# Low parts of the split operands in the edge stage: subtraction on VectorE in place of a TensorE product and a ScalarE copy

**Profile.** How to read it: one execution, slowest core, us unless ns; L and a number is a source line. 1 busy time by engine, 2 the same in 40 slices (tenths; PEclk the granted TensorE clock), 3 DMA queues, 4 the chain that set the end, 5 groups by cost and what they waited for, 6 DMA issues and landing times.

```text
span 224.3 us, 3338 instructions
## 1 busy us (share of the span) xinstructions
PE 202.6 (90%) x1147; PEld 159.9 (71%) x1147; DVE 154.4 (69%) x340; ACT 96.3 (43%) x233; POOL 36.9 (16%) x67
## 2 busy tenths in 40 slices
PE   3305969999999999899999999999999999999993
PEld 1205857777777767788888888778886788876882
DVE  7979896999999993342424997769925986353322
ACT  3559697999998721232321001143222630132100
POOL 6647000000000000799000000292000000000000
PEclk9999979999999999999999999999999999999999
DMA  5930060000000600004000000000000002200022
GB/s 180 391 80 0 4 188 0 0 3 0 1 3 1 180 10 1 4 22 165 0 3 0 0 1 0 0 3 0 0 0 0 3 0 94 94 3 0 1 94 94
DMA packets 5969, 9.11 MB, mean 41 GB/s; under 512 B 1344, under 2 KB 1728, under 8 KB 5952
## 3 DMA queue, kind: packets, MB, share of 16 engines
q1 hardware_dynamic: 5808, 8.83, 11.6%
q10 hardware_dynamic: 144, 0.07, 0.1%
HBM read 6.80 MB, written 2.10 MB: 40 GB/s over the span
## 4 chain that ended last, share of the span: by engine, by line
PE 83%; DVE 9%; ACT 5%; issue 1%; DVEq 0%
PE bank L591 20%; PE bank L717 20%; PE bank L682 13%; PE bank L647 10%; PE bank L803 9%; ACT statn L460 3%; PE bank L710 3%; PE bank L747 2%; PE bank L788 1%; DVE statn L934 1%; DVE wgl L947 1%; DVE stats L961 1%; PE bank L617 1%; DVE onehot L924 1%; DVE moving L982 1%
## 5 line engine op out<-in xcount | busy, mean ns | idle before, releaser
L682 PE MATMUL bank<-moving,statn 128*128 128x288 bf16 (+5 forms) x384 | 46.0, 267 | 11.2 <-DVE moving L982 11.1
L682 PEld LDWEIGHTS bank<-moving,statn 128*128 128x128 bf16 x384 | 31.3, 107 | 25.8 <-DVE moving L982 13.8
L460 ACT ACTIVATE statn<-onehot,w_res 128x128 bf16<-128x128 bf16 x128 | 39.1, 395 | 0.1
L717 PE MATMUL bank<-hwh,aTh 128*128 128x512 f32 x64 | 26.0, 407 | 1.0 <-DVE aTl L898 1.0
L898 DVE TENSOR_TENSOR aTl<-bank,aTh 128x512 fp32r<-128x512 f32 x16 | 10.4, 686 | 22.3 <-ACT aTh L393 22.3
L717 PE MATMUL bank<-hwl,aTh 128*128 128x512 f32 x64 | 25.1, 392 | 0.0
L717 PE MATMUL bank<-hwh,aTl 128*128 128x512 f32 x64 | 24.9, 390 | 0.0
L975 DVE TENSOR_TENSOR adj<-adj,bank 128x288 f32 (+5 forms) x53 | 19.4, 366 | 5.1 <-PE bank L682 4.2
L934 DVE TENSOR_TENSOR statn<-onehot,w 128x1024 bf16<-128x1024 bf16 x32 | 22.3, 707 | 0.0
L393 ACT CAST aTh<-bank 128x512 fp32r<-128x512 f32 x16 | 8.8, 586 | 24.0 <-PE bank L710 24.0
L982 DVE TENSOR_TENSOR moving<-iota_win,col 128x1152 bf16<-128x1152 bf16 (+4 forms) x25 | 16.8, 673 | 1.5 <-DVE offs L1026 1.0
(11 more groups left out here) (158 smaller groups left out, 393.8 us busy)
## 6 DMA issues: line engine op xcount, KB each, us to landing
x_sb<-in_x_dram SPq DMA_DIRECT2D x8, 256.0 KB, 6.4
out_dram<-y_sb SPq DMA_DIRECT2D x8, 256.0 KB, 2.0
stage<-in_L_gnn_W_dram SPq DMA_DIRECT2D x1, 1024.0 KB, 5.9
stage<-in_L_ffn_W_dram SPq DMA_DIRECT2D x1, 1024.0 KB, 5.0
biasb<-in_L_gnn_bias_dram SPq DMA_DIRECT2D x1, 256.0 KB, 5.3
dst_i<-in_dst_dram ACTq DMA_DIRECT2D x1, 64.0 KB, 2.2
src_i<-in_src_dram SPq DMA_DIRECT2D x1, 64.0 KB, 2.0
ew<-in_edge_weight_dram SPq DMA_DIRECT2D x1, 64.0 KB, 2.7
```

The lines of the kernel that those rows point to most:

```text
L460: ins = act.activation(statn[:, b % 3, 2, i, :], onehot[:, b, i, :], ACT.Copy, scale=w_res[:, 1, b * BT + i:b * BT + i + 1])
L682: ins = pe.matmul(bank[2 + g % HB][:, 0:win * SH], statn[:, q % 3, part, t % BT, :], moving[:, t % MR, 0:win * SH], start=part == 0 and t ...
L717: ins = pe.matmul(abank(("gnn", t))[:, :], a[:, cb, s * P:(s + 1) * P], bb[:, cb, :], start=first and m == 0, stop=last and m == 2)
```

**Old kernel.**

- time, median of 3: 224.45 us (224.38 to 226.03)
- profiled execution: time, span: 226.02 us, 224.3 us
- granted TensorE clock, mean: 0.992
- busy: TensorE, VectorE, ScalarE, GpSimd: 202.6, 154.4, 96.3, 36.9 us
- 56 to 64 us: TensorE, VectorE, ScalarE busy: 8.00, 8.00, 7.41 of 8.00 us
- 64 to 72 us: the same: 8.00, 7.51, 6.58 of 8.00 us
- 72 to 80 us: the same: 8.00, 7.80, 5.86 of 8.00 us
- 80 to 88 us: the same: 8.00, 5.07, 1.17 of 8.00 us
- 40 to 88 us: products with `minus` (L628, L632): 12, of 0.48 us each; 0.23 to 0.29 us each in the chain of waits

**Reference program.**

```python
def layernorm(x):                       # over the last axis
    m, v = mean(x), var(x)
    return (x - m) / sqrt(v + 1e-5)

# x [1024, 512]; src, dst, edge_weight [16384], dst sorted; all f32 / int32
HW   = layernorm(x) @ W                              # W [512, 512]
msgs = edge_weight[:, None] * HW[dst]                # edge_row = src, edge_col = dst
x    = x + relu(segment_sum(msgs, src, 1024) + bias)

xf  = layernorm(x)
tw  = routing_weights(xf, Wr, br, Wgate, bgate)      # 4 groups x 4 experts, two of each kept
out = 0
for e in range(16):
    out += tw[:, e:e+1] * ((silu(xf @ W1[e]) * (xf @ W3[e])) @ W2[e])
x = x + out
```

**Patch.** The lists of what is taken by TensorE and ScalarE lose the tiles 4 to 7 of x and 3 to 5 of HW. VectorE gets a new function, called at the end of each batch for what ScalarE rounds in it, that subtracts the high part for those tiles. Rounding, products and tiles stay.

```diff
--- before.py
+++ after.py
@@ -211,10 +211,9 @@
             ROUND[2 * t + 4] = [("hw", t)]
 
         TAKE = {2: [("x", 0), ("x", 1)], 5: [("hw", 0), ("x", 2)]}
-        for t in range(3, NT):
-            TAKE[2 * t] = [("x", t)]
-        for t in range(1, 6):
-            TAKE[2 * t + 5] = TAKE.get(2 * t + 5, []) + [("hw", t)]
+        TAKE[6] = [("x", 3)]
+        for t in range(1, 3):
+            TAKE[2 * t + 5] = [("hw", t)]
         TAKEN = [u for q in sorted(TAKE) for u in TAKE[q]]
         NORMALIZE = {1: [0, 1], 3: [2, 3], 5: [4], 7: [5], 9: [6], 11: [7]}
 
@@ -952,6 +951,16 @@
                 v.wait_ge(S["hw_hi"], t + 1)
                 v.tensor_tensor(hwl[:, t, :], bank[6 + t % 2][:, :], hwh[:, t, :].bitcast(F32),
                                 ALU.subtract).then_inc(S["hw_lo"], 1)
+
+            def rest_use(use):
+
+                what, t = use
+                if use in TAKEN:
+                    return
+                if what == "hw":
+                    return hw_rest(t)
+                tr_rest(use, nTl[:, t % 3, :, :].rearrange("p k r -> p (k r)"), tbank(use)[:, :],
+                        nTh[:, t % 3, :, :].rearrange("p k r -> p (k r)"))
 
             def x_stats(ts):
 
@@ -1039,6 +1048,8 @@
                     x_stats((6, 7)).then_inc(S["std_req"], 1)
                 if q == 4:
                     roots(2)
+                for use in ROUND.get(q, []):
+                    rest_use(use)
                 if q == 8:
                     v.wait_ge(S["spanned"], 4)
                     v.tensor_reduce(spanm[:, :], span[:, :], AX_X, ALU.max).then_inc(S["spanned"], 1)
```

**Outcome.** New time over old: 1.0128, so slower.

| | before | after |
|---|---|---|
| time, median | 224.43 us (224.38 to 226.03, 4 runs) | 228.34 us (226.95 to 228.54, 4 runs) |
| profiled execution: time, span | 226.02, 224.3 us | 228.34, 226.6 us |
| busy: TensorE, VectorE, ScalarE | 202.6, 154.4, 96.3 us | 201.3, 158.3, 92.8 us |

The ratio is 1.0128, with a 95% interval from 1.0081 to 1.0175: slower. On that footing the change costs 226.95 - 224.4 = 2.55 us.

What follows compares the result with a forecast made beforehand. The prediction took VectorE to set the edge stage's pace: seven subtractions add 4.3 us, less 0.8 us slack, so 224.45 + 3.5 = about 228.0 us, range 225.8 to 229.2 us; slower by over 1%: 0.78.

Steps and rivals of the forecast that it cites:

- VectorE has no slack to take them in: Edge stage, about 50 to 83 us: VectorE first waits for TensorE at 82.28 us, so has no time to give before.
- a subtraction costs its start-to-start time: VectorE, ends of batches 7 and 9 to 14: each subtraction lasts 691 ns but costs about 0.62 us.
- TensorE's 1.7 us: Edge stage: seven removed products, 0.23 to 0.26 us each on the chain, save 1.7 us, which become idle time.
- the sum, 3.5 us predicted: Last batch: its product comes 4.3 - 0.8 = 3.5 us later, and everything behind the stage moves with it.
- 4.3: VectorE's stream ahead of the last batch: seven subtractions at about 0.62 us add about 4.3 us.
- The slack of the last batch's product: Last batch: `moving` ends at 81.68 us, its product starts at 82.45 us, leaving 0.77 us of slack.
- The way to the other side: Edge stage: hidden VectorE slack takes the subtractions, TensorE keeps the pace with 1.7 us less, 222.7 us; no separate chance given.

**Why the prediction was right, and where its sum was off.**

**The main cause.** The change puts seven instructions on VectorE between 50 and 84 us, where it had almost no time left, and so VectorE's stream takes over the pace from TensorE's. Before, the chain of waits lies on TensorE alone from 40 to 90 us; with the change it lies on VectorE from 56.66 to 84.99 us. Seven subtractions added alone, on other data and with every TensorE product and ScalarE copy kept, took 227.26 us where the kernel before takes 224.4: 2.85 us. The whole change costs 2.55 us, lowest run to lowest run. Before, VectorE was busy 8.00, 7.51 and 7.80 of 8.00 us in the stretches from 56 to 80 us, and TensorE 8.00 in each. With the change VectorE is busy 8.00 in each and TensorE falls to between 7.02 and 7.40, because `moving` comes late: its weight loads waited 7.5 us for it, before 1.4 us. Relieving the kernel with the change on VectorE moved the time by just what the stream became shorter: with half-sized `statn` tiles 0.95 us of stream and 1.0 us of time, with seven `onehot` tiles left out 1.57 and 1.6 us. The kernel before did not gain from the latter at all (224.38 us).

**Right in the main: VectorE has no slack to take them in.** The prediction saw that VectorE first waits for TensorE at 82.28 us, concluded that it had no time to give away up to there, and put every subtraction in full on the path. Moving all seven subtractions behind the second addition of the next batch gave 227.16 us, no better than the change's 226.95, so no slack lay there either. But the prediction looked only at waits for TensorE; about 0.66 us of other gaps was free, as told below. The Trainium skill says in Perfetto Trace Analysis, section Optimizing Scalar/DVE Operations, that where the vector engine is saturated it may make sense to offload work to ScalarE. The change goes the other way, from a ScalarE busy 6.58 of 8.00 us between 64 and 72 us to a VectorE that is full, and the 2.55 us that it costs agree with that rule.

**Right: a subtraction costs its start-to-start time, not its duration.** It lasts 0.68 us and the next instruction starts after 0.60 us, with an operand in PSUM or without; the prediction had 0.62. The same section of the Trainium skill says that the acknowledgement of an instruction's writes overlaps with the next instruction; the 0.08 us here agree with it.

**Right but for one product: TensorE's 1.7 us do not show.** With the seven products taken away and nothing given to VectorE the time fell by 1.1 us only, to 223.34 us: TensorE ran into VectorE's `moving` at 75.7 us. With the subtractions on top, what is left of the saving is the 0.25 us of one product. The prediction let all 1.7 us turn into idle time.

**Off: the sum, 3.5 us predicted, 2.55 us measured.** Two terms were left out, and one was a little off.

1. VectorE's stream got only 3.5 us longer, not 4.3. Seven times 0.60 is 4.2 us, and gaps that VectorE had before closed. At 71.9 us the kernel before has a gap where the program reads a register (`nbody`):

```profile
70.76 0.67 DVE L934 TENSOR_TENSOR statn<-onehot,w 128x1024 bf16<-128x1024 bf16 x1
71.92 0.76 DVE L982 TENSOR_TENSOR moving<-iota_win,col 128x1152 bf16<-128x1152 bf16 x1 [0.49 <-issue]
```

From `statn` to `moving` it takes 1.16 us there, in other batches 0.60. With the change the subtraction stands ahead of the read and covers it:

```profile
73.56 0.67 DVE L952 TENSOR_TENSOR hwl<-bank,hwh 128x512 fp32r<-128x512 f32 x1
74.16 0.73 DVE L991 TENSOR_TENSOR moving<-iota_win,col 128x1152 bf16<-128x1152 bf16 x1
```

So this subtraction lengthened the stream by 0.04 us, not 0.60. Ahead of the last batch's `moving` another 0.10 us closed, since `statn` had stood 0.70 us before it (80.22 to 80.92 us):

```profile
80.22 0.68 DVE L934 TENSOR_TENSOR statn<-onehot,w 128x1024 bf16<-128x1024 bf16 x1
```

4.2 - 0.56 - 0.10 is 3.5 us, which is what the last `moving` shows: 3.31 us later by the two profiles, and 0.20 us for the head start of the profile after.

2. The slack of the last batch's product was 0.71 us rather than 0.77, since a product that waits for `moving` starts 0.06 us after it ends. This term the prediction had about right (0.8).

3. The last of the seven products stood behind the first group of the last batch. Its 0.25 us come off even when VectorE sets the pace. So 3.5 - 0.7 - 0.25 = 2.55 us.

The forecast of 228.0 us lies near the measured median of 228.34 us partly by luck: three of the four runs of the change were on the level that is 1.4 us higher, three of the four before were not. Lowest run to lowest run the forecast of 3.5 us was 1 us too high.

**The way to the other side that the prediction named, 222.7 us,** had VectorE take in the subtractions in hidden slack and TensorE keep the pace. Taking the products away without adding the subtractions did not reach it either (223.34 us).

**What stays open.** That all of the loss goes once VectorE has room is not shown. With seven onehot tiles left out the change came down by 1.6 us to 225.36 us, while the kernel before did not move (224.38 us). This tells that the change is paced by VectorE and the kernel before is not, but the loss was not cleared, because a left-out instruction of 0.60 us shortened the stream by only 0.34 us where it stood between two chained additions.

**What to carry to other kernels.**

Where two engines feed each other and both are full, work can't be traded one for one: of the 1.7 us saved on one engine all but 0.25 us turned into waiting, while of the 4.2 us added to the other 3.5 us went on its stream and 2.8 us on the path. Ask of the receiving engine when it first waits for the other; if it does not wait before the end of the stage, price what it gets at the full start-to-start time. Then subtract the gaps of its own that the new instructions will cover (all its idle time, not only waits for the other engine), the slack at the last hand-over, and whatever was removed behind it. The price of an instruction that is added and the gain of one that is left out differ: the left-out one may have stood over a wait or a register load.

**What the runs showed of the hardware.**

- Launches of one kernel fall on levels. In the profiles of the kernel before and of the change the mean granted TensorE clock was 0.72 between 28 and 34 us; TensorE had idled for 1.9 and 2.5 us ahead of 29.9 us, waiting for VectorE's `moving`. In the run with the seven subtractions alone it idled for 2.9 us at the same place and the clock stayed at 1.00. The launches with the fall took 1.4 to 1.6 us longer (before: 226.02 and 224.4 us). The granted clock is a mean over the two levels, 1.2 and 2.4 GHz. Why it falls in one launch and not in another is open.

The same stretch of the kernel before, of the change, and of the run with the seven subtractions alone (stretch, length, then the busy time of TensorE products, weight loads, VectorE, ScalarE, GpSimd, each with its instructions, then granted clock, DMA share, GB/s):

```profile
28.00:34.00 6.00, 4.14 (x22) 3.23 (x23) 6.00 (x16) 6.00 (x18) 0.00 (x0) 0.72 0.60 176
```

```profile
28.00:34.00 6.00, 4.13 (x25) 3.53 (x26) 6.00 (x16) 6.00 (x19) 0.00 (x0) 0.72 0.60 176
```

```profile
28.00:34.00 6.00, 4.12 (x35) 3.50 (x36) 6.00 (x15) 6.00 (x19) 0.00 (x0) 1.00 0.57 176
```

- The other upset is on VectorE near the start: one small instruction took 2.02 us in the profile of the change with half-sized `statn` tiles and 0.65 us in that of the change, and the next instruction came 1.4 us later (9.42 instead of 8.05 us).

```profile
7.37 2.02 DVE L914 TENSOR_SCALAR base<-gmin 128x3 f32<-128x3 f32 x1
```

```profile
7.36 0.65 DVE L914 TENSOR_SCALAR base<-gmin 128x3 f32<-128x3 f32 x1
```

Why it takes longer is not in the trace.
